# A gathered cross network: the last block's rows in two parts, and a flatter schedule of gathers

### What is the reference?

```python
e = jnp.stack([tbl_f[ids[:, f]] for f in range(48)], axis=1)        # 512 x 48 x 32, gathered rows
x0 = jnp.transpose(e, (0, 2, 1)); xk = x0                           # per (sample, k): 48 features
for i, (W, b) in enumerate(((W0, b0), (W1, b1))):                   # W0 (48*48, 128), W1 (48*64, 128)
    cross = jnp.einsum('bkf,bkg->bkfg', x0, xk).reshape(512, 32, -1)
    z = jax.nn.relu(jnp.einsum('bkc,cd->bkd', cross, W) + b)
    if i != 1:
        xk, direct = jnp.split(z, 2, axis=2)
    else:
        direct = z
    results.append(direct)
z = jnp.concatenate(results, axis=2).sum(axis=1)                    # 512 x 192
h = jnp.concatenate([z, dense_ctx], axis=1)
h = relu(h @ W_top1 + b_top1); h = relu(h @ W_top2 + b_top2); y = h @ W_top3
```

### What does the change do?

The last block is gathered in two parts of 24 gathers each through `grouped` and `rows`, as the third block is. The list of gathers gives seven a step up to step 13 and six and a quarter after that, to step 25. The y picks and the transposes stand one pair earlier in the step on TensorE.

```diff
-PARTS = [4, 4, 2, 1]
+PARTS = [4, 4, 2, 2]
...
-PE_RIGHT = {0: (13, 1), 1: (14, 1), 2: (0, 0), 3: (0, 0), 4: (2, 0), 5: (5, 0), 6: (8, 0), 7: (11, 0)}
-PE_ROWS = 14
+PE_RIGHT = {0: (13, 1), 1: (14, 1), 2: (0, 0), 3: (0, 0), 4: (1, 0), 5: (4, 0), 6: (7, 0), 7: (10, 0)}
+PE_ROWS = 13
...
 def gathers_of_step(s):
 
     todo = [(n, j) for n in range(GATHERED_FIRST, len(PART_LIST)) for j in range(gathers_in(n))]
-    done = [min(len(todo), (0, 2)[x] if x < 2 else 12 + 39 * (x - 2) // 5) for x in (s, s + 1)]
+    done = [min(len(todo), 2 * x if x < 2 else 7 * x - 5 if x < 14 else 93 + 25 * (x - 14) // 4) for x in (s, s + 1)]
     return todo[done[0]:done[1]]
```

### What does the profiler show before the change?

The page is one execution under the profiler, slowest core; times in us unless marked ns, Lnnn a source line. Parts: engine busy times, 40 slices in busy tenths (PEclk is TensorE's granted clock), DMA queues, the critical chain, the costliest instruction groups (busy, mean ns, idle before and its releaser), DMA issues.

```text
span 1001.1 us, 10559 instructions
## 1 busy us (share of the span) xinstructions
PE 927.4 (93%) x3592; PEld 629.6 (63%) x3592; DVE 869.7 (87%) x786; ACT 550.3 (55%) x586; POOL 800.4 (80%) x455
## 2 busy tenths in 40 slices
PE   0579999999998599999999999999999999999988
PEld 0346766666665466666666766666666766767654
DVE  4359999989989399999999999999999999999981
ACT  1245655556555155556655555665656566565632
POOL 7668999999895699999999999997767667667751
PEclk9989999999999799999999999999999999999999
DMA  4616313343331232235333342233322322223000
GB/s 151 160 23 162 73 47 60 78 90 81 88 72 44 57 82 47 54 77 97 82 82 81 86 66 48 68 81 78 78 77 77 77 67 51 53 66 104 1 1 7
DMA packets 62310, 71.95 MB, mean 72 GB/s; under 512 B 28001, under 2 KB 31329, under 8 KB 62002
## 3 DMA queue, kind: packets, MB, share of 16 engines
q1 hardware_dynamic: 54834, 67.16, 27.8%
q0 software_dynamic: 6144, 3.16, 2.2%
q10 hardware_dynamic: 1280, 0.97, 0.4%
HBM read 65.74 MB, written 3.15 MB: 69 GB/s over the span
## 4 chain that ended last, share of the span: by engine, by line
PE 59%; POOL 25%; DMA 3%; issue 3%; DVE 3%; ACT 3%; SPq 2%; POOLq 0%; ACTq 0%; DVEq 0%
PE acc L478 18%; POOL prod_lo L390 18%; PE acc L500 12%; PE acc L489 11%; PE acc L490 10%; POOL grouped L382 6%; PE right L458 4%; PE right L433 2%; DVE prod L662 2%; ACT prod_hi L722 2%; POOL rows L382 2%; DMA x_dram<-x_full 1%; SPq L307 1%; DMA rows<-grouped 1%; ACT xs L714 1%
## 5 line engine op out<-in xcount | busy, mean ns | idle before, releaser
L390 POOL TENSOR_TENSOR prod_lo<-prod,prod_hi 128x1024 fp32r<-128x1024 f32 x256 | 613.1, 2399 | 123.1 <-ACT prod_hi L722 120.5
L662 DVE TENSOR_TENSOR prod<-right,left 128x1024 f32<-128x1024 f32 x416 | 493.0, 1217 | 70.2 <-PE right L458 57.7
L722 ACT CAST prod_hi<-prod 128x1024 fp32r<-128x1024 f32 x256 | 269.8, 1054 | 238.8 <-DVE prod L662 234.3
L500 PE MATMUL acc<-prod_lo,w_hi 128*128 128x512 f32 x768 | 305.0, 478 | 22.8 <-POOL prod_lo L390 22.7
L489 PE MATMUL acc<-prod_hi,w_hi 128*128 128x512 f32 x768 | 306.0, 398 | 14.2 <-issue 7.3
L478 PE MATMUL acc<-prod,w_full 128*128 128x512 f32 x640 | 303.6, 597 | 3.8 <-DVE prod L662 3.8
L490 PE MATMUL acc<-prod_hi,w_lo 128*128 128x512 f32 x768 | 302.4, 394 | 0.0
L500 PEld LDWEIGHTS acc<-prod_lo,w_hi 128*128 128x128 f32 x768 | 142.3, 189 | 125.4 <-issue 73.2
L478 PEld LDWEIGHTS acc<-prod,w_full 128*128 128x128 f32 x640 | 121.4, 190 | 95.9 <-issue 78.0
L489 PEld LDWEIGHTS acc<-prod_hi,w_hi 128*128 128x128 f32 x768 | 145.0, 189 | 56.4 <-issue 12.5
L382 POOL DMA_INDIRECT grouped<-in_tables,idx x144 | 140.2, 973 | 48.2 <-issue 24.7
(11 more groups left out here) (49 smaller groups left out, 283.7 us busy)
## 6 DMA issues: line engine op xcount, KB each, us to landing
left<-x_dram SPq DMA_DIRECT2D x189, 256.0 KB, 3.7
left<-x_dram SPq DMA_DIRECT2D x95, 80.0 KB
x_dram<-x_full SPq DMA_DIRECT2D x32, 96.0 KB, 1.9
grouped<-in_tables,idx POOLq DMA_INDIRECT x144, 2.5
prod<-in_w_split SPq DMA_DIRECT2D x2, 1024.0 KB, 7.7
rows<-grouped SPq DMA_DIRECT2D x30, 48.0 KB, 3.8
left<-x_dram ACTq DMA_DIRECT2D x3, 256.0 KB, 4.0
rows<-grouped SPq DMA_DIRECT2D x4, 192.0 KB, 6.6
```

Of the source, the lines that this page charges most:

```text
L390: nc.gpsimd.tensor_tensor(prod_lo[:, n % SPLIT_RING], prod[:, RING_NO[s, j] % RING], prod_hi[:, n % SPLIT_RING].bitcast(F32), ALU.subtract) \
L500: last = nc.tensor.matmul(acc, w_hi[:, 2 * w + e, :], prod_lo[:, n % SPLIT_RING, e, :], start=False, stop=(final(s, j) and e == 1))
L662: nc.vector.tensor_tensor(prod[:, n % RING], r, two, ALU.mult).then_inc(multiplied, 1)
L722: nc.scalar.copy(prod_hi[:, n % SPLIT_RING], src).then_inc(hi_ready, 1)
```

### How long did it take before?

| | |
|---|---|
| time, median of 3 (lowest to highest) | 1004.86 us (1003.71 to 1005.45) |
| profiled execution, its own time | 1002.86 us |
| its span in the trace | 1001.1 us |
| TensorE matmul busy | 927.4 us (93%) |
| VectorE busy | 869.7 us (87%) |
| GpSimd busy | 800.4 us (80%) |
| ScalarE busy | 550.3 us (55%) |
| mean granted TensorE clock | 0.99 |

### What did the forecast say?

The prediction took TensorE to bound the kernel outside one hole. Gains of 20.5 us against 2 us for more transposes gave net -18.5, less small new waits: 1004.9 - 17.9 = 987 us, range 981 to 994.

### Did it help?

Faster: a run takes 3.2% less time than it did.

The kernel took 971.7 us (median of 4, 971.11 to 972.39) against 1004.29 us for the kernel before beside it: a ratio of 0.9676, 95% interval [0.9659, 0.9692].

A forecast was written before the change was run, and what follows sets the result against it.

The forecast's parts named there:

- the hole: TensorE's stall at 312 to 350 us, behind gather 73: 14.1 us idle and some 2.4 us of fallen clock would go.
- The other waits for prod_lo: TensorE's other 8.6 us of waits, as GpSimd catches up: about half, 4 us, would go.
- TensorE is busy 148 of 150 us, so it is the bound: In the stretches on either side of the hole, TensorE was taken to bound the kernel, busy 148 of 150 us.
- The cost of 32 more transposes: Last block, transposed in eight pieces instead of four: 32 more TensorE instructions, 64 ns apart, 2 us at most.
- New waits at the parts' last gathers: Small new waits, for which the forecast gain was lowered from 18.5 to 17.9 us.
- the way to slower: Steps 2, 14, 18, 22: last gathers landing 5 to 6 us late would give 1010 us; slower 0.05.

### Why was the prediction too small by half?

A step is one tile's pass, about 28 us, in which GpSimd makes eight low parts (prod_lo) of products for TensorE and issues the step's gathers between them; the hole is TensorE's one wait of 14.1 us for such a low part, up to 335.8 us.

The main cause of the measured 32.6 us: two different stalls of TensorE behind GpSimd went away, two waits of GpSimd for a regrouping, 18.6 us in steps 8 and 9 (16.2 of it the hole), and 0.8 us in each of the 16 steps with eight gathers, 12.8 us together. The prediction priced the hole rightly and took the rest for its aftermath. With a list that takes the hole out and leaves eight gathers in most steps, the kernel took 988.3 us against 1004.9; with only the picks and transposes moved one pair earlier and the hole left in, 989.8 us; with only the new list and the last block in two parts, 976.2 us.

**The hole: right.** The prediction took the long wait around 320 us for gather 73, the first of the third block, whose half of the buffer `grouped` still held rows that SyncE had not regrouped, and priced it at 14.1 us of idle TensorE and 2.4 us of fallen clock, 16.5 us. The chain of waits of the kernel before that it went by (start, duration, what):

```profile
318.63 0.59 ACT x_full L713
319.24 1.91 DMA x_dram<-x_full
...
328.51 0.61 SPq L301
329.17 3.01 DMA rows<-grouped
332.43 0.95 POOL grouped L382
333.40 2.36 POOL prod_lo L390
```

Against an ordinary step with eight gathers, the interval with the hole was 16.2 us longer (45.15 against 28.95). With the parts in two, the old places and this gather first in step 11, the interval was 28.21 us. The granted clock of 0.84 after the idle stretch (a mix of 1.2 and 2.4 GHz) came behind TensorE's idle 14 us, and the clock is 1.00 in that stretch now.

**The other waits for prod_lo: the step that failed.** The prediction took the other 8.6 us of these waits for GpSimd catching up after the hole, and said that half of them, 4 us, would go. In place of these 4 us the runs showed about 15: 12.8 us in the steps with eight gathers and 2.4 us in step 8. Two things were wrong in the step.

First, what they were. They stand in steps 3 to 6 as well, long before the hole, and in 15 of the 16 steps with eight gathers (none is listed in step 20, which took as long as its neighbours), so that nothing was being caught up. About 2.6 us of them belong to a second, smaller wait of GpSimd for a regrouping, in step 8, which cost that step 2.4 us. The others come from a chain that closes on itself once a step. The chain of waits of the kernel before, from 141.61 to 162.55 us (start, duration, what):

```profile
141.61 0.46 PE acc L500 x2
142.07 1.04 PE right L433 x16
143.11 0.02 issue
143.14 0.03 ACT x_full L713
...
143.62 0.58 ACT xs L714
144.20 0.95 ACT prod_hi L722
145.15 0.07 issue
145.22 2.40 POOL prod_lo L390
...
147.77 0.95 POOL grouped L382
...
159.34 2.43 POOL prod_lo L390
161.77 0.04 issue
161.81 0.73 PE acc L500 x2
```

ScalarE stands in wait for the transposes, copies x twice (0.58 us each), and only then makes the high part that GpSimd needs. GpSimd then works without a wait, five low parts of 2.40 us with a gather of 0.96 us between each, while TensorE does its matmuls up to the fifth of these low parts, where it waits. That sets the next step's transposes later by as much, and the round repeats. It can be cut at two places, and the runs show both: a gather less in it (976.2 us with only the list and the parts changed), or transposes one pair earlier (992.6 us with them alone and the hole left in). Each alone takes the early steps from 28.95 to 29.00 us down to between 28.15 and 28.30 us. So the two parts of the change (list and parts; picks and transposes) overlap: alone they brought 28.7 and 15.1 us, 43.8 us together, and both at once 32.6 us. Between lie 11.2 us (8.0 by the spans of the traces). By the step times, 6.8 us of them are time that either part takes away in the other fourteen steps with eight gathers, and 3.1 us lie in steps 8 and 9, which the earlier places shortened too.

The earlier transposes alone don't free all steps, because a second limit lies just behind the chain. From 145.22 to 159.34 us in the rows above GpSimd takes 3.53 us for a low part and the gather behind it, so for eight of them 28.2 us. Early steps, where TensorE itself needs 28.16 us, hardly feel that; with picks and transposes moved but eight gathers kept, steps 19 to 21 took 28.25 to 28.30 us, where TensorE needs 27.74. The flatter list takes that away as well.

Second, what they cost. Such a wait is listed as 0.33 to 0.49 us, but its step was 0.8 us longer. TensorE's timeline around such a wait in the kernel before, and at the same pair in the kernel after (start, duration):

```profile
160.80 0.39 PE L489 MATMUL acc<-prod_hi,w_hi 128*128 128x512 f32 x1
161.03 0.39 PE L490 MATMUL acc<-prod_hi,w_lo 128*128 128x512 f32 x1
161.81 0.73 PE L500 MATMUL acc<-prod_lo,w_hi 128*128 128x512 f32 x2 [0.40 <-POOL prod_lo L390]
162.39 1.88 PE L478 MATMUL acc<-prod,w_full 128*128 128x512 f32 x4
```

```profile
160.12 0.39 PE L490 MATMUL acc<-prod_hi,w_lo 128*128 128x512 f32 x1
160.35 0.62 PE L500 MATMUL acc<-prod_lo,w_hi 128*128 128x512 f32 x2
160.80 1.88 PE L478 MATMUL acc<-prod,w_full 128*128 128x512 f32 x4
```

Matmuls that follow one another start 0.23 us apart, though each is shown 0.39 us long (the profile models their ends). With the wait the next start comes 0.78 us later, 0.55 us lost where 0.40 are listed, and the pair behind it takes 0.58 us instead of 0.45. The Trainium skill ("TensorE: Matmul & The Clock Gate", Step-by-step: what each phase is for) says the same of the mechanism: the drain of one matmul is hidden under the next one's start, so that the lone matmul pays it. The trace agrees with that in the two lengths, 0.39 and 0.23 us, as far as modelled ends can show it; that a wait costs more than its listed time is shown by the steps, 0.8 us longer.

**"TensorE is busy 148 of 150 us, so it is the bound": true, and misleading.** The prediction took from it that there was little to win outside the hole. From 100 to 250 us the kernel after does 618 instructions of TensorE where the kernel before did 605. The busy share counts the ends of matmuls, shown past the next one's start, as work. The Trainium skill ("Perfetto Trace Analysis", Identifying the Most-Contended Engine) warns that the matmul busy share is no good measure of how near the limit TensorE is, since pipelined instructions look smaller. This trace agrees that the share misleads, with 1% more busy time for 2% more instructions; here it made TensorE look busier than it was.

**The cost of 32 more transposes: somewhat too low.** Forecast were 2 us at most, 64 ns each. Over the last block's steps (22 to 29) the lead over the kernel before shrinks from 31.4 to 29.6 us, 1.8 us, but that is a net figure. With the same places and the last block in one part, these eight steps took 219.2 us, and 222.2 us in the kernel after, TensorE busy throughout in both: 2.9 us, or some 90 ns for each transpose more. The kernel before took 220.4 us for them, 1.1 us of which the earlier places gave back.

**New waits at the parts' last gathers: none.** The prediction allowed 0.6 us for small ones and named late gathers in steps 2, 14, 18 and 22 as the way to slower (by the list, step 4 is one more such step). TensorE waits nowhere from 90 to 900 us in the kernel after.

**Not seen: the last step.** From the last start of z but one to the last, the time fell from 23.50 to 22.04 us, 1.5 us. With only the list and the parts changed it was 22.73 us, with only the picks and transposes moved 22.78 us, so each gives about half. The half of the first comes with the last block in two parts: it was 22.73 us too with these parts, the old places and eight gathers in most steps. With the transposes alone it was 25.06 us, but this cost nothing: the top layers' first matmul, which waited for a load, came 25.80 us after the last z but one, against 25.71 us before. So the other half needs the earlier y picks. What each of them shortens at the end was not followed.

The sum in the traces, with the net 1.8 us for the last block's steps: 18.6 + 12.8 - 1.8 + 1.5 = 31.1 us, of 31.5 us between the two spans.

### What carries over to other kernels?

Where a wait of the engine that sets the pace stands at the same place in every step, look for a chain that closes once a step; the wait's price is the difference of two steps, with it and without, times their number, and here its listed length understated it. Before calling a stretch bound by TensorE, compare its instructions per time between steps that should be alike: here steps with seven and with eight gathers stood side by side in the trace of before, 28.21 and 28.97 us. A part of a change that removes an extra piece of work and a part that starts the same chain earlier may be worth the same microseconds; don't add them.

### What did the runs show of the hardware that was not expected?

A wait of TensorE listed as 0.40 us delayed its work by about 0.7 us on the rows above, and its step by 0.8 us. An indirect gather held GpSimd for 0.96 us beside low parts of 2.40 us, so with the transposes in their old place eight gathers instead of seven in a step of 28 us were enough to make the chain through GpSimd the pacemaker, with TensorE still shown 98.6% busy (28.60 of 29.00 us). With the transposes one pair earlier, the same step took 28.3 us with eight gathers.

The two steps of the kernel before, with eight and with seven gathers:

```profile
151.60:180.60 29.00, 28.60 (x117) 19.43 (x116) 26.91 (x24) 16.80 (x18) 26.85 (x17) 1.00 0.38 77
...
238.54:266.75 28.21, 28.21 (x117) 19.70 (x116) 26.54 (x24) 16.91 (x19) 25.77 (x16) 1.00 0.27 71
```

Both show 117 matmuls. GpSimd's busy time differs by 1.08 us, the step by 0.79 us.
